# Causal attention on one core: mask products on TensorE against one VectorE instruction that masks, copies and takes the maximum

## What was changed

The mask products are left out. In their place VectorE's reduction becomes one instruction, `tensor_tensor_reduce`: it reads the scores in PSUM and the mask in SBUF, writes -(score + mask) to `sm` in SBUF and its minimum, which is the negated maximum, to `nmax`. The mask now covers 257 columns (129 zeros in front of the triangle), of which 129-key steps use the last 129. The exponential reads `sm` from SBUF with scale -1. `sm` and `nmax` have two halves, by the group's parity; `sm` lies in the tile `watt`, whose contents nobody reads in this stage. A score bank is free when the instruction on VectorE has run (`max_done`), not when the exponential has, and VectorE waits for the exponentials of two groups before, where it writes `sm` again. The two casts to bf16 in the first stage go, and the mask's load is 257 instead of 128 columns wide.

```diff
@@ -286,8 +286,6 @@
                     done(V.tensor_tensor(v[:, 1, :, m:2 * m], tv[:, 0, 1, :, 0:m], tv[:, 1, 0, :, 0:m], ALU.add))
                 dve.sem_inc(powers_ready, 1)
 
-            V.tensor_copy(at["identb"][:], at["ident"][:])
-            V.tensor_copy(at["maskb"][:], at["mask"][:])
             dve.wait_ge(high_ready, 2)
             V.tensor_tensor(at["wl"][:], at["watt"][:], at["wh"][:].bitcast(f32), ALU.subtract)
             V.tensor_tensor(at["ol"][:], at["wo"][:], at["oh"][:].bitcast(f32), ALU.subtract)
@@ -344,16 +342,16 @@
 
     shapes = {
         "watt": [128, DM // 128, 6 * 128], "wo": [128, DM // 128, DM], "battn": [128, 6], "bo": [128, DM],
-        "ident": [128, 128], "mask": [128, 128],
+        "ident": [128, 128], "mask": [128, 1 + 2 * 128],
         "selh": [128, 4, 128],
         "selv": [128, 4, 128],
         "quad": [128, 4],
     }
     tiles = {n: ctx.enter_context(nc.sbuf_tensor("at_" + n, s, mybir.dt.float32)) for n, s in shapes.items()}
     loads = [(t[:], T[n].partition_broadcast(128) if n == "bo" else T[n]) for n, t in tiles.items()]
-    f32, bf16, fr = mybir.dt.float32, mybir.dt.bfloat16, mybir.dt.float32r
+    f32, fr = mybir.dt.float32, mybir.dt.float32r
     made = {
-        "identb": ([128, 128], bf16), "maskb": ([128, 128], bf16), "power": ([128, 1], f32),
+        "power": ([128, 1], f32),
         "wh": ([128, DM // 128, 6 * 128], fr), "wl": ([128, DM // 128, 6 * 128], fr),
         "oh": ([128, DM // 128, DM], fr), "ol": ([128, DM // 128, DM], fr),
         "kz": ([128, 2, 4, 1 + 128], f32), "kT": ([128, 2, 2 + 2 * 128], f32), "r2": ([128, 2, 128], f32),
@@ -413,7 +411,7 @@
         pb = lambda name, shape, dt=f32: ctx.enter_context(nc.psum_tensor("at_" + name, shape, dt))
         sem = lambda name: ctx.enter_context(nc.semaphore("at_" + name))
         bias, bo, ident, selh, selv, quad = (inputs[n] for n in ("battn", "bo", "ident", "selh", "selv", "quad"))
-        identb, maskb, power = (inputs[n] for n in ("identb", "maskb", "power"))
+        mask, power = inputs["mask"], inputs["power"]
         wh, wl, oh, ol = (inputs[n] for n in ("wh", "wl", "oh", "ol"))
         kz, kT, r2 = (inputs[n] for n in ("kz", "kT", "r2"))
         st6 = sb("st6", [128, 2, 6])
@@ -432,7 +430,8 @@
         qT = sb("qT", [128, 2, 4, 256])
         vT = sb("vT", [128, 256])
         vtok = sb("vtok", [128, 2, 2, HD])
-        nmax = sb("nmax", [128, 4])
+        nmax = sb("nmax", [128, 2, 4])
+        sm = inputs["watt"][:].rearrange("q k d -> q (k d)")[:, 0:8 * NK].rearrange("q (g m k) -> q g m k", g=2, m=4)
         pg = sb("pg", [128, 2, 4, NK])
         pt = sb("pt", [128, 4, 3, 512])
         rp = sb("rp", [128, 2, 128])
@@ -504,24 +503,23 @@
                     def scores(n, j):
                         b, p, g = n // 2, n % 2, 4 * n + j
                         for m in range(4):
-                            pe.wait_ge(exp_done, it * (4 * GROUPS) + 4 * g + m + 1)
+                            pe.wait_ge(max_done, it * (4 * GROUPS) + 4 * g + m + 1)
                             if p == 1 and j == 0 and m == 0:
                                 pe.wait_ge(keys_ready, it * (2 * NB) + 2 * b + 2)
                             pe.sem_inc(turn, 1)
                             keys = 129 if p == 0 else NK
                             if p == 0:
-                                nc.tensor.matmul(S[m][:, 0:keys], qT[:, b % 2, m, 0:128], kz[:, b % 2, j, :],
-                                                 start=True, stop=False, skip_group_check=True)
+                                last = nc.tensor.matmul(S[m][:, 0:keys], qT[:, b % 2, m, 0:128], kz[:, b % 2, j, :],
+                                                        start=True, stop=True)
                             else:
                                 for q_, k_ in ((qh, kh), (qh, kl), (ql, kh)):
-                                    nc.tensor.matmul(S[m][:, 0:keys + 1], q_[:, b % 2, m, :], k_[:, b % 2, j, :],
-                                                     start=(q_ is qh and k_ is kh), stop=False, skip_group_check=True)
-                            nc.tensor.matmul(S[m][:, keys - 128:keys], identb[:], maskb[:], start=False, stop=True,
-                                             skip_group_check=True).then_inc(sc_full, 1)
+                                    last = nc.tensor.matmul(S[m][:, 0:keys + 1], q_[:, b % 2, m, :], k_[:, b % 2, j, :],
+                                                            start=(q_ is qh and k_ is kh), stop=(q_ is ql))
+                            last.then_inc(sc_full, 1)
 
                     def transpose_probs(g):
                         n, j = divmod(g, 4)
-                        pe.wait_ge(exp_done, it * (4 * GROUPS) + 4 * g + 8)
+                        pe.wait_ge(exp_done, it * (4 * GROUPS) + 4 * g + 12)
                         for kc in range(1 + n % 2):
                             bank, uses = transposed(it, ("p", g, kc))
                             pe.wait_ge(tp_free[bank], uses)
@@ -593,7 +591,7 @@
             def _(act):
                 A = nc.scalar
                 act.sem_inc(tp_free[0], 1)
-                act.sem_inc(exp_done, 4)
+                act.sem_inc(exp_done, 8)
                 with act.Fori(0, ITERS) as it:
                     def evacuate(use, dst, view):
                         bank, uses = transposed(it, use)
@@ -632,11 +630,12 @@
                         act.wait_ge(p0_done, it * GROUPS + g + 1)
                         for m in range(4):
                             keys = 129 if n % 2 == 0 else NK
-                            act.wait_ge(max_done, it * (4 * GROUPS) + 4 * g + m + 1)
+                            act.wait_ge(max_done, it * (4 * GROUPS) + 4 * g + m + 5)
                             if m == 0 and j == 0:
 
                                 act.wait_ge(pv_done, it * STEPS + n + 1)
-                            A.activation(pg[:, g % 2, m, 0:keys], S[m][:, 0:keys], ACT.Exp, bias=nmax[:, m:m + 1],
+                            A.activation(pg[:, g % 2, m, 0:keys], sm[:, g % 2, m, 0:keys], ACT.Exp, scale=-1.0,
+                                         bias=nmax[:, g % 2, m:m + 1],
                                          accum_out=r2[:, n % 2, 4 * j + m:4 * j + m + 1]).then_inc(exp_done, 1)
 
                     def take_probs(g):
@@ -689,6 +688,7 @@
                 def normalize(q, h):
                     V.tensor_scalar(xn[:, q, :], h, mv[:, q, 0:1], rstd[:, q:q + 1], ALU.subtract, ALU.mult).then_inc(xn_ready, 1)
 
+                dve.sem_inc(max_done, 4)
                 dve.sem_inc(stats, 1)
                 dve.sem_inc(aggr, 1)
                 dve.sem_inc(xn_ready, 1)
@@ -727,7 +727,7 @@
                         n, j = divmod(g, 4)
                         if j == 0:
                             dve.wait_ge(pv_done, it * STEPS + n + 1)
-                        dve.wait_ge(exp_done, it * (4 * GROUPS) + 4 * g + 8)
+                        dve.wait_ge(exp_done, it * (4 * GROUPS) + 4 * g + 12)
                         dve.sem_inc(dve_turn, 1)
                         V.tensor_copy(r2[:, n % 2, 32 + 4 * j:36 + 4 * j],
                                       pg[:, g % 2, :, 0:1].rearrange("q m o -> q (m o)")).then_inc(p0_done, 1)
@@ -748,8 +748,10 @@
                             keys = 129 if n % 2 == 0 else NK
                             dve.wait_ge(sc_full, it * (4 * GROUPS) + 4 * g + m + 1)
                             dve.wait_ge(exp_done, it * (4 * GROUPS) + 4 * g + m + 1)
-                            V.tensor_reduce(out=nmax[:, m:m + 1], in_=S[m][:, 0:keys], axis=AX.X, op=ALU.max,
-                                            negate=True).then_inc(max_done, 1)
+                            first = NK - keys
+                            dve.sem_inc(dve_turn, 1)
+                            V.tensor_tensor_reduce(sm[:, g % 2, m, 0:keys], S[m][:, 0:keys], mask[:, first:first + keys],
+                                                   -1.0, 3.0e38, ALU.add, ALU.min, nmax[:, g % 2, m:m + 1]).then_inc(max_done, 1)
 
                     def take_probs(g):
                         n, j = divmod(g, 4)
@@ -759,7 +761,7 @@
                             evacuate(("p", g, kc), pt[:, j, n % 2 + kc, :], lambda t: t[:])
 
                     def reciprocals(n):
-                        dve.wait_ge(exp_done, it * (4 * GROUPS) + 16 * n + 16 + 4)
+                        dve.wait_ge(exp_done, it * (4 * GROUPS) + 16 * n + 16 + 8)
                         V.reciprocal(r2[:, n % 2, 0:16], r2[:, n % 2, 0:16]).then_inc(rec_ready, 1)
 
                     def context(n):
@@ -1642,7 +1644,7 @@
         "selh": selh,
         "quad": (row // 32 == np.arange(4)).astype(np.float32),
         "selv": np.roll(selh, 32, axis=0),
-        "mask": np.where(col <= row, 0.0, -3e38).astype(np.float32),
+        "mask": np.concatenate([np.zeros((128, 129), np.float32), np.where(col <= row, 0.0, -3e38).astype(np.float32)], axis=1),
```

## What the kernel has to compute

```python
q = qkv[..., :D].reshape(B, S, H, hd)
k = qkv[..., D:D + hd]
v = qkv[..., D + hd:]
scores = jnp.einsum('bqhd,bkd->bhqk', q, k) * scale
causal = jnp.tril(jnp.ones((S, S), dtype=bool))
scores = jnp.where(causal, scores, jnp.finfo(scores.dtype).min)
attn = jax.nn.softmax(scores, axis=-1)
ctx = jnp.einsum('bhqk,bkd->bqhd', attn, v).reshape(B, S, D)
out = ctx @ c_proj_w.T + c_proj_b
```

## The kernel as it stood

| | |
|---|---|
| median of 3 runs | 1386.21 us (1382.37 to 1389.91) |
| the profiled execution | 1387.62 us |
| its span, first to last instruction | 1385.5 us |
| mean granted TensorE clock | 0.927 |
| PE busy in the span | 1070.7 us (77%) |
| DVE busy | 634.3 us (46%) |
| ACT busy | 360.6 us (26%) |
| POOL busy | 401.1 us (29%) |

### One profiled run, no edit

One profiled execution on the slowest core, in us unless ns is written; L12 is line 12 of the kernel. 1 busy time (PEld: TensorE's weight loads), 2 busy tenths in 40 slices (PEclk: granted clock), 3 DMA queues, 4 the chain that ended last, 5 costly groups with the idle time before them and its releaser, 6 DMA issues. The chain is left out here.

```text
span 1385.5 us, 22778 instructions
## 1 busy us (share of the span) xinstructions
PE 1070.7 (77%) x5648; PEld 651.1 (47%) x5649; DVE 634.3 (46%) x1459; ACT 360.6 (26%) x1030; POOL 401.1 (29%) x585
## 2 busy tenths in 40 slices
PE   0443378888868888859897599899889888988893
PEld 0343367777657777634344244344344343444341
DVE  8999644544434644464967332222222222222220
ACT  2111044454425545412100022222112122222220
POOL 0000032022021222010028435444444344534453
PEclk9766689999979999979998699999999999999997
DMA  4144400000000000020051466666667666565754
GB/s 150 26 67 77 77 1 2 1 1 1 2 2 1 1 1 1 1 70 0 1 191 52 148 188 146 162 131 199 180 169 210 190 149 173 128 160 124 212 127 77
DMA packets 51195, 124.66 MB, mean 90 GB/s; under 512 B 21664, under 2 KB 22688, under 8 KB 46384
## 3 DMA queue, kind: packets, MB, share of 16 engines
q0 software_dynamic: 19296, 47.10, 17.6%
q1 hardware_dynamic: 31824, 76.63, 17.3%
HBM read 176.35 MB, written 35.44 MB: 153 GB/s over the span
## 5 line engine op out<-in xcount | busy, mean ns | idle before, releaser
L1452 PE MATMUL ex_gu<-ex_wt,ex_xT 128*128 x680 | 331.2, 611 | 7.7 <-issue 4.8
L1576 POOL DMA_INDIRECT out_dram<-ex_ys,ex_sidx x84 | 134.1, 1596 | 242.8 <-issue 126.4
L1452 PEld LDWEIGHTS ex_gu<-ex_wt,ex_xT 128*128 128x128 f32 x680 | 123.9, 195 | 139.5 <-issue 139.5
L1519 DVE COPY ex_xT<-ex_tx 128x512 f32<-128x512 f32 x86 | 59.4, 691 | 256.7 <-PE ex_tx L1443 256.7
L1489 PE MATMUL ex_y<-ex_wt,ex_actT 128*128 x336 | 158.9, 596 | 0.0
L1511 ACT ACTIVATE ex_ys<-ex_y,ex_share 128x512 f32<-128x512 f32 x84 | 57.7, 687 | 342.1 <-PE ex_y L1489 205.5
L639 ACT ACTIVATE at_pg<-at_S,at_nmax 128x129 f32<-128x129 f32 (+1 forms) x256 | 104.9, 423 | 71.8 <-DVE at_nmax L751 63.0
L751 DVE TENSOR_REDUCE at_nmax<-at_S 128x1 f32<-128x129 f32 (+1 forms) x256 | 81.9, 353 | 78.1 <-PE at_S L519 72.5
L1546 POOL DMA_INDIRECT ex_xg<-x_rows,ex_gidx x90 | 90.4, 1005 | 73.7 <-POOL ex_gidx L1543 71.6
L1534 DVE TENSOR_TENSOR ex_act<-ex_sil,ex_uc 128x256 f32<-128x256 f32 x84 | 36.5, 434 | 163.3 <-ACT ex_sil L1505 163.3
L329 PE MATMUL ssm_ps<-ssm_v,ssm_q 64*64 64x64 f32 x1024 | 46.5, 273 | 63.6 <-DVEq L287 63.6
(11 more groups left out here) (304 smaller groups left out, 2000.2 us busy)
## 6 DMA issues: line engine op xcount, KB each, us to landing
ex_wt<-in_wexp_dram SPq DMA_DIRECT2D x89, 1536.0 KB
x_rows<-rt_xa SPq DMA_DIRECT2D x16, 272.0 KB
ssm_rows<-ssm_c SPq DMA_DIRECT2D x8, 512.0 KB, 3.8
H<-ssm_rows SPq DMA_DIRECT2D x16, 256.0 KB, 5.6
out_dram<-H SPq DMA_DIRECT2D x16, 256.0 KB
at_watt<-in_watt_dram SPq DMA_DIRECT2D x1, 1536.0 KB, 8.7
ex_xg<-x_rows,ex_gidx POOLq DMA_INDIRECT x90, 4.5
out_dram<-ex_ys,ex_sidx POOLq DMA_INDIRECT x84, 4.9
```

The costliest lines, as they stand in the source:

```text
L1452: last = M(gu[n % 2][:], xT[n % 2][:, kc, :], wt[:, bass.ds(base + kc * 2 * FF, 2 * FF)], start=(kc == 0), stop=(kc == KC - 1))
L1519: V.tensor_copy(xT[n % 2][:].rearrange("p k t -> p (k t)"), tx[:]).then_inc(tx_taken, 1)
L1576: P.indirect_dma_start(T["acc"], bass.IndirectOffsetOnAxis(ap=sidx[n % 2][:], axis=0), ys[n][:], None, compute_op=ALU.add).then_inc(scatte ...
```

## Forecast, written ahead of the run

TensorE was taken as the engine to relieve in attention's loop, with waits hiding most of its 29.4 us. The terms summed to -7.7 + 52x, -4.1 us at x = 0.07: 1382.1 us from 1386.21, range 1369 to 1394.

## Timing with the edit

Faster: a run takes 0.57% less time than it did.

The changed kernel takes 1377.65 us (median of 20 runs, 1371.93 to 1383.59), the kernel before in the same session 1384.23 us (20 runs, 1380.30 to 1392.12). The ratio is 0.9943, with a 95% interval of 0.9927 to 0.9958: 7.9 us less (5.8 to 10.1; the two medians alone lie 6.6 us apart). The forecast was 4.1 us less, 1382.1. The time lies inside the range, but the gain is about twice the forecast: 0.57%, just on the faster side of 0.5% (the interval reaches down to 0.42%), where "within 0.5%" had the larger chance (0.51 against 0.35). The profiled span is 1373.9 us (before 1385.5), at a mean clock of 0.926.

The account below looks back on a forecast made before the run.

Parts of the forecast that it names:

- x: Extra time of VectorE's new instruction for delivering its minimum: 0.07 us taken, 0 to 0.20 for the range.
- even, first half: Even steps before context block `r`, 6 places: two groups of mask leave the path, -0.88 us each, -5.3 in all.
- even, second half: Even steps, exponentials to projection, 6 places: masks are beside the chain, which grows by 0.2 + x us each.
- odd, first half, batch 2: Odd steps before `r` in batch 2, 2 places: masks leave, new instructions lie in front, -0.86 + 5x us each.
- the same, batches 1 and 3: Odd steps before `r`, 4 places: only the chain's earlier start is won, -0.2 + 5x us each.
- first step of each pass: Up to its first `r`, 2 places: exponentials and reductions hold it, -0.2 + 5x us each.
- slope 52: The summed terms' growth with x: 52 us of kernel time per us of x.
- early release: Score banks freed after the maximum: called nearly worthless, with some 0.13 of 0.52 us per place left to win.
- the price of the SBUF source: ScalarE's exponential reading SBUF instead of PSUM: 0.05 us more per instruction, 0.2 us per group of four.
- TensorE's time comes out whole: Rival: all 29.4 us leave attention's loop, 1356.8 us; half-way -11 to -25; chance 0.12 for whole or half.
- Dear instruction: Rival: VectorE's new instruction in front of `cl` and `r` costs x from 0.28, over +7 us; chance 0.14.
- only balances: Rival: x between 0.15 and 0.28 us eats the gain, 0 to +7 us, centre 1389; chance 0.14.

Follow-up runs that it names:

- e4: The changed kernel with a one-column VectorE copy in front of each new instruction: 1379.40 us, ratio 0.9955 to the kernel before.
- e3: The changed kernel, but a score bank is freed by the exponential again: 1381.88 us, ratio 0.9974 to the kernel before.
- e5: e3 with the masked scores written back to PSUM and read there by the exponential: 1380.80 us, ratio 0.9956 to the kernel before.
- e2: The kernel before without the mask products, nothing in their place (causal mask left out): 1382.58 us, ratio 0.9972; passes 363.5 us against 373.2.
- e11: e9 without the mask products (causal mask left out): passes 344.4 us, 1362.50 us in one run.
- e9: The kernel before with the edits of e6 and e7: 1369.74 us, ratio 0.9876 to the kernel before.
- e6: The changed kernel with the context split (`ch`, `cl`) one group earlier, `ch` before the four exponentials: 1378.10 us, ratio 0.9937 to the kernel before.
- e7: The changed kernel without TensorE's wait for its own transposes; ScalarE waits instead: 1372.42 us, ratio 0.9899 to the kernel before.
- e8: The changed kernel with the edits of e6 and e7 together: 1362.34 us, ratio 0.9829 to the kernel before.

## Looking back

### Why the prediction came out as it did

The mechanism was right and the size off by half. Term by term, distances in the first pass, after less before:

| term of the sum | forecast each, x = 0.07 | measured each | forecast, measured total |
|---|---|---|---|
| even, first half, 6 | -0.88 | -0.84, -0.64, -0.71 | -5.3, -4.4 |
| even, second half, 6 | +0.27 | +0.15, +0.14, +0.15 | +1.6, +0.9 |
| odd, first half, batch 2, 2 | -0.51 | -0.72 | -1.0, -1.4 |
| the same, batches 1 and 3, 4 | +0.15 | -0.23, -0.25 | +0.6, -1.0 |
| first step of each pass, 2 | +0.15 | -0.79 | +0.3, -1.6 |
| odd, second half, 6 | +0.12 | +0.21, +0.01, +0.04 | +0.7, +0.5 |
| last batch, 2 | -0.5 | -0.63 | -1.0, -1.3 |

The totals double the first pass (forecast -4.1, measured -8.3; the passes as a whole, with what lies between these terms, give -8.9).

**The term that was mis-sized is x**, "a third of the upper end". I took it from ScalarE's read-back, of which most is hidden; on VectorE it is hidden almost whole (0.345 against 0.33). The formula with x = 0.015 gives -6.9 us. That is 2.8 us of the error. Of the 2 us that are left, 1.3 are the first steps. The other terms missed by up to 0.9 us each way (the forecast was too good for even first halves, too bad for batches 1 and 3) and cancel, which is luck; the rest lies between the terms.

**The slope 52 was too steep**, which matters little at x = 0.015 (0.3 us). e4 measured about 30, and its steps show where: the 5x in front of odd `r` is 0.8x to 2.5x. In batches 1 and 3 `r` waits for ScalarE's copy (below: 1.43 us idle, 0.81 before), behind exponentials that follow each other at 0.50 us (256.20, 256.69, 257.19 in the timeline of after). VectorE, at 0.36 a tile there (255.94, 256.30), stays ahead of them, so that not every x adds up. These places win a quarter of a us each instead of losing.

```profile
258.39 0.30 PE L541 MATMUL at_tp<-at_ident,at_r 128*128 128x128 f32 x1 [1.43 <-ACT at_pt L600]
```

**The early release is not nearly worthless.** I weighed it against the waits of L517, where the self wait of 0.39 stands behind it, and never priced the first steps of the passes. e3 gives it 3.0 us, most of them there. The first step is the term that missed by most (+0.15 forecast, -0.79 measured). The slower exponential is little of it: in e5, with the late release, the old exponential and a somewhat dearer VectorE instruction, the first step still takes 16.39 us (e3 16.49). How much is the new instruction was not isolated. e2's first step, 16.31 us against 15.95 before, says nothing against the release: it contains the half clock, without which it would be an estimated 15.4.

**What held:** the mask's cadence and its third that reaches the path; the price of the SBUF source (0.045 for 0.05); the even second half, which grows and doesn't shrink; the wait for `cl` (8.7 to 13.3, "towards 15"); L517's wait turned into TensorE's own; the clock in the passes (1.00). The exponentials' records came out 28 to 30 ns under their forecast, their distance as forecast. Even first halves came out 0.04 to 0.24 short. Perhaps the chain of the eighth exponential becomes the next floor; that was not tested, but it fits the idle of 0.49 in front of `r` at 240.08, where 0.39 is the self wait's.

**The rivals.** "TensorE's time comes out whole" is refuted by e2: with nothing put in its place, 9.7 of 29.4 (an estimated 11.7 at full clock). "Dear instruction" and "only balances" are refuted by x = 0.015. Why TensorE's 29 us are worth only some 9 even in e11 was my open question. e9 and e11 show that the two waits which I named are not the reason, since the masks are worth no more without them. With them gone, TensorE waits for the exponentials, 13.5 us in 16 places in e9 and 17.5 in 20 in e11; before, such waits stood in 28 places (14.1 us), but at about 0.5 each and mostly on top of its own 0.39. It fits that the chain maximum, exponential, transposes, copy goes round once per group and sets the steps beside TensorE's own queue. That this is all of the rest was not isolated.

### What to carry to other kernels

Work taken from the busiest engine comes out only in the stretches in which that engine's queue is last: mark these stretches first, between its waits, and price the rest at the growth of the chain that holds them. Where two things end together in front of a wait, an edit to one shows little, and a pair of edits can be worth more than their sum (e6, e7, e8: 18.1 us against 5.1, or against some 9.6 with half clock taken out): try them together before you drop either. Before you explain a distance that doesn't fit, look at TensorE's granted clock in just that stretch: the mean over the loop hides short stretches at half clock, which moved e2, e6 and e7 by 1.5 to 3 us here. Read the cost of an instruction from the distance to the next one, not from its record or from the number of its records.

### What the hardware showed unexpectedly

The accumulator read of the VectorE instruction is a record of 82 ns that costs 15 ns of distance. With its output in PSUM in place of SBUF, the same instruction takes 454 ns (421) and the read 141 ns (82). A VectorE subtraction of 128x512 with both inputs in SBUF takes 1.63 us or 1.64 beside a GpSimd addition and 0.69 without one, and a copy of four columns 1.11 instead of 0.17. TensorE's wait for its own last transpose shows as 0.39 us of idle. Its granted clock fell to 0.50 for 3.4 us in the middle of a busy loop in e2, e6 and e7, and the gap between the two passes varies by 3 us from trace to trace, mostly with that clock, which is as large as most effects studied here.
